# Later stacks behind the first row of maxima, and the products with the values two steps later, in a two-layer decoder

### What is the reference?

```python
# layer 0, causal; layer 1, full: queries, keys and values from x
att = softmax(mask(q @ k.T / 4), axis=-1)      # over the keys
y = (att @ v) @ W_proj.T + b_proj
# layer 1, cross: keys and values from ctx; the softmax runs over the queries
scores = einsum('bhqd,bhkd->bhqk', q, k) / 4
attn = softmax(scores, axis=2)                  # axis 2 is q
out = einsum('bhqk,bhkd->bhqd', attn, v) @ Wo + bo
```

### What does the change do?

In the schedule before the first slot, the stacks of groups 0 and 1 stay where they were. Those of groups 2 and 3 move behind the eight score products by query of group 0 and its row of maxima (`A`, `M`), and the four bias additions to the values (`V`) are put between them. In batches of the cross attention `PV` is issued two steps later: the first in a group at j = 6 instead of 4, and the last two and the copy of the output (`O`) at j = 2 and j = 4 of the next slot instead of 0 and 2. The output projections (`OUT`) stay at j = 5 and 7.

```diff
--- before.py
+++ after.py
@@ -109,6 +109,9 @@
     first = b == 0 and g == 0
     preps = {0: {3: 0, 4: 1, 6: 2, 7: 3}, 1: {1: 4, 3: 5, 4: 6, 6: 7}}.get(g, {})
     rests = {0: {7: 2}, 1: {0: 3, 2: 4, 4: 5}}.get(g, {})
+
+    late = 2 if kinds[b] == "cross" else 0
+    last_late = 2 if has_last and kinds[last[0]] == "cross" else 0
     for j in range(2 * NT):
         yield "S", b, g, j
         if first and maxima:
@@ -127,24 +130,26 @@
                 yield "STACK", b, NG - 1, 0
         if j % 2 and (j > 1 or has_last):
             yield "W", *((b, g) if j > 1 else last), (j - 3) // 2 % NT
-        if j == 0 and has_last:
+        if j < last_late and j == 0:
+            yield "PV", *last, NT - 3
+        if j == last_late and has_last:
             yield "PV", *last, NT - 2
         if j == 2:
             if g == 0 and nxt is not None:
                 yield "LN2", nxt, 0, 0
             if rows and not first:
                 yield "M", *rows, 0
-            if has_last:
-                yield "PV", *last, NT - 1
-                yield "O", *last, 0
+        if j == 2 + last_late and has_last:
+            yield "PV", *last, NT - 1
+            yield "O", *last, 0
         if j == 5 and rows and first:
             yield "M", *rows, 0
         if j == 3 and divides:
             yield "Z", *last, 0
         if j == 4 and divides and last[1] % 2:
             yield "N", *last, 0
-        if j >= 4 and j % 2 == 0:
-            yield "PV", b, g, (j - 4) // 2
+        if j >= 4 + late and j % 2 == 0:
+            yield "PV", b, g, (j - 4 - late) // 2
         if j in (5, 7) and has_last and last[1] % 2:
             yield "OUT", *last, (j - 5) // 2
         if nxt is not None and j in preps:
@@ -167,21 +172,26 @@
         yield "PREP", 0, use, 0
         if 2 <= use < 6:
             yield "LO", 0, use, 0
-        if use in (3, 5):
-            yield "STACK", 0, use - 3, 0
-            yield "STACK", 0, use - 2, 0
-    for g in range(NG):
-        yield "V", 0, g, 0
-    if kinds[0] != "cross":
-        for j in range(2 * NT):
-            yield "A", 0, 0, j
-        yield "M", 0, 0, 0
+        if use == 3:
+            yield "STACK", 0, 0, 0
+            yield "STACK", 0, 1, 0
+    yield "V", 0, 0, 0
+    for j in range(2 * NT):
+        yield "A", 0, 0, j
+    yield "M", 0, 0, 0
+    yield "STACK", 0, 2, 0
+    yield "V", 0, 1, 0
+    yield "STACK", 0, 3, 0
+    yield "V", 0, 2, 0
+    yield "V", 0, 3, 0
     for b in range(len(kinds)):
         for g in range(NG):
             yield from attention_slot(kinds, b, g)
 
     b, g = len(kinds) - 1, NG - 1
     yield "W", b, g, NT - 1
+    if kinds[b] == "cross":
+        yield "PV", b, g, NT - 3
     yield "PV", b, g, NT - 2
     yield "PV", b, g, NT - 1
     yield "O", b, g, 0
```

### Where does the old version spend its time?

The page is one execution under the profiler, slowest core; times in us unless marked ns, Lnnn a source line. Parts: engine busy times, 40 slices in busy tenths (PEclk is TensorE's granted clock), DMA queues, the critical chain, the costliest instruction groups (busy, mean ns, idle before and its releaser), DMA issues. The chain is left out here.

```text
span 1971.8 us, 32181 instructions
## 1 busy us (share of the span) xinstructions
PE 1569.6 (80%) x11072; PEld 1117.7 (57%) x11072; DVE 1191.7 (60%) x2003; ACT 932.7 (47%) x1745; POOL 609.2 (31%) x887
## 2 busy tenths in 40 slices
PE   4789986855969996378888977877760799999996
PEld 2455443555969996233333322322240799999996
DVE  3555553451458885377677467575743477787773
ACT  1344452121346663036546556466721466666662
POOL 5243420015004443624334343233015221222222
PEclk8799998956989998679999997676755899999998
DMA  5122211163058985434232222122015567777763
GB/s 142 25 52 51 49 34 33 53 168 112 28 155 235 232 232 127 117 77 96 45 80 60 61 41 52 34 55 40 9 44 174 158 202 213 219 204 201 210 193 80
DMA packets 211537, 216.56 MB, mean 110 GB/s; under 512 B 33393, under 2 KB 187378, under 8 KB 211346
## 3 DMA queue, kind: packets, MB, share of 16 engines
q1 hardware_dynamic: 176626, 175.10, 30.2%
q0 software_dynamic: 34752, 39.43, 11.3%
HBM read 139.48 MB, written 38.96 MB: 90 GB/s over the span
## 5 line engine op out<-in xcount | busy, mean ns | idle before, releaser
L638 ACT ACTIVATE l1a_sb_probs<-l1a_s_ps,l1a_sb_kmax 128x512 f32<-128x512 f32 x256 | 173.1, 684 | 95.9 <-issue 72.8
L1783 PE MATMUL l1m_xg_ps<-l1m_sb_xrows_hi,l1m_sb_hi 128*128 128x256 f32 x736 | 209.2, 284 | 1.4 <-DVE l1m_sb_xrows_lo L1705 1.4
L1783 PE MATMUL l1m_xg_ps<-l1m_sb_xrows_hi,l1m_sb_lo 128*128 128x256 f32 x736 | 208.9, 284 | 0.0
L1783 PE MATMUL l1m_xg_ps<-l1m_sb_xrows_lo,l1m_sb_hi 128*128 128x256 f32 x736 | 208.8, 284 | 0.0
L445 POOL DMA_DIRECT2D l1a_sb_kst<-l1a_sb_hi x256 | 125.5, 494 | 267.8 <-PE l1a_s_ps L758 236.3
L573 DVE TENSOR_REDUCE l1a_sb_kmax<-l1a_s_ps 128x2 f32<-128x1024 f32 x128 | 155.3, 1220 | 83.4 <-PE l1a_s_ps L758 83.3
L539 DVE TENSOR_REDUCE l1a_sb_mx<-l1a_s_ps 128x2 f32<-128x1024 f32 x128 | 154.1, 1219 | 75.2 <-PE l1a_s_ps L721 75.1
L1629 POOL DMA_INDIRECT sum_dram<-l1m_sb_xy,l1m_sb_xnote x46 | 79.8, 1734 | 322.5 <-DVE l1m_sb_xy L1755 315.5
L644 ACT ACTIVATE l1a_sb_probs<-l1a_s_ps 128x1024 f32<-128x1024 f32 x128 | 128.0, 1022 | 104.7 <-PE l1a_s_ps L758 104.5
L539 DVE TENSOR_REDUCE l0a_sb_mx<-l0a_s_ps 128x2 f32<-128x256 f32 (+3 forms) x128 | 103.4, 821 | 93.6 <-PE l0a_s_ps L732 92.2
L758 PEld LDWEIGHTS l1a_s_ps<-l1a_sb_qst,l1a_sb_kst 49*128 49x128 f32 (+1 forms) x512 | 51.6, 211 | 166.6 <-issue 102.6
(11 more groups left out here) (332 smaller groups left out, 4199.1 us busy)
## 6 DMA issues: line engine op xcount, KB each, us to landing
l1m_sb_raw<-in_l1m_w SPq DMA_DIRECT2D x184, 256.0 KB
l0m_sb_raw<-in_l0m_w SPq DMA_DIRECT2D x96, 256.0 KB
l1m_sb_raw<-in_l1m_w SPq DMA_DIRECT2D x23, 1024.0 KB
l0m_sb_raw<-in_l0m_w SPq DMA_DIRECT2D x24, 512.0 KB
l1a_sb_qst<-l1a_sb_hi SPq DMA_DIRECT2D x256, 32.0 KB, 2.3
l1a_sb_kst<-l1a_sb_hi POOLq DMA_DIRECT2D x256, 32.0 KB, 2.0
rows_dram<-const_blank SPq DMA_DIRECT2D x2, 2967.0 KB, 24.1
l0m_sb_xrows<-rows_dram SPq DMA_DIRECT2D x23, 258.0 KB, 4.2
```

Of the source, the lines that this page charges most:

```text
L638: ins = act.activation(probs[:, n % 8, e, :], at[:, e, :], ACT.Exp, bias=kmax[:, n % 4, e:e + 1], accum_out=zsum[:, n % 4, e:e + 1])
L1783: ins = pe.matmul(at, s, m, start=n == 0, stop=n == len(passes) - 1)
```

### How fast was the old version?

| | |
|---|---|
| median of 3 runs | 1979.07 us (1970.0 to 1981.77) |
| profiled execution | 1973.59 us, span 1971.8 us |
| PE / DVE / ACT / POOL busy | 80% / 60% / 47% / 31% |
| exponentials of the cross attention (L638) | 256, 684 ns each |
| key maxima of the cross attention (L573) | 128, 1220 ns each |
| products with values of the cross attention (L783) | of PE's waits before them, 47.4 us end with the scaled values (L591), 43.5 us with the exponentials |

### What was expected?

It took TensorE's wait for the maxima row in SyncE's queue and the cross attention's loop through VectorE as the bounds; 27 + 15 = 42 us, 1979 - 42 = 1937 us, range 1915 to 1958.

### Did it help?

New time over old: 0.9723, so faster.

The change takes 1917.68 us (median of four runs, 1916.56 to 1924.69) against 1978.67 us for the kernel before. The ratio on record is 0.9723, with a 95% interval of 0.9683 to 0.9762; the two medians alone divide to 0.969.

A forecast was written before the change was run, and what follows sets the result against it.

The forecast's parts named there:

- 15 for the cross attention: Cross attention: net gain counted at 15 us, after 32 us from the loop and 14 us against it.
- The start of each call: Before the first product by keys: maxima row leaves SyncE's queue earlier, 27 us over both calls, all on the path.
- The forecast terms were 14 and 13: Starts of the attention calls: first product by keys some 14 us earlier in the first, 13 counted in the second.
- The loop in the cross attention: Product, scores, maximum, scaling take 3.25 us for two steps; two steps later saves 0.5 us per pair, 32 us.
- The deduction of 14 us: Cross attention, step 5: TensorE waits for an exponential and the late output copy, some 2 us in each of seven slots.
- the batches which also prepare the next one gain less: Cross attention: batches also preparing the next one are held by the projection buffer and gain less; no separate size given.

### Why was the prediction right, and where it was off?

The kernel became faster for two independent reasons. With the new start alone (the stacks of groups 2 and 3 behind the first row of maxima, the cross attention as before) it took 1947.62 us, with the new cross attention alone 1941.92 us, against 1975.93 us for the kernel before in those runs: 28.3 and 34.0 us. Together they gave 61.0 us, from 1978.67 to 1917.68, where 42 were forecast, 27 for the start and 15 for the cross attention. The miss is in the cross attention, and the time lies only 2.7 us inside the fast end of the range; that it fell inside owes as much to the range's width as to the sum.

- **The start of each call, forecast at 27 us: borne out.** The row of maxima waited in SyncE's queue behind 24 query transfers that nobody needed yet. Moving only these 24 transfers, with GpSimd's order untouched, gave 1943.06 us, beside 1969.2 us for the kernel before in those runs; moving only GpSimd's key transfers and additions gave 1973.0 us, the time of before. In the trace the row leaves at 39.50 instead of 53.74 us and the first product by keys starts 13.8 us earlier; the second call gains 14.2 us up to its cross attention (24.9 less the 10.7 that it starts earlier). The forecast terms were 14 and 13. It missed a small loss: in the first call 2.6 of the 13.8 us are lost again, because GpSimd comes to the normalization of the next batch 4.5 us after its statistics. The loss comes with the earlier start and not with GpSimd's new order: with the query transfers alone moved, the products by keys of the first call again span 252.2 us, against 249.9 before and 252.6 after. The Trainium skill says in "DMA: Bandwidth & Descriptors", section "Issuing engines are not separate DMA queues", that issuing from several engines saves only the time to initiate a transfer, "which is usually small relative to the DMA itself". One issue took about 0.63 us here, about a quarter of the median of 2.3 us from issue to landing for layer 1's query stacks, so for one transfer the trace agrees; the 24 in a row held the row back for 14 us.

- **The loop in the cross attention, forecast at 0.5 us for each of 64 pairs of steps, 32 us before deductions: the mechanism is shown, its price is the term that was mis-sized.** A product with the values waited for values that VectorE scaled behind the key maximum of scores which TensorE issues only after the product before. When the scaling was moved two steps later together with the product, the loop came back at 3.25 us for two steps, TensorE waited 53.2 us for scaled values (47.4 before, 1.2 after the change), and the whole gain of the cross attention went: 1946.83 us, where the new start alone takes 1947.62. The distance between scaling and product is the main cause of this half of the gain. But the forecast priced every pair at 3.25 us, from rows in which TensorE had its full clock. At the lower clock the same loop took 4.42 us, here in the last batch of the kernel before:

```profile
1429.98 1.93 PE L783 MATMUL l1a_o_ps<-l1a_sb_probs,l1a_sb_vscaled 128*32 128x512 f32 x8 [1.50 <-DVE l1a_sb_vscaled L591]
...
1432.68 1.23 DVE L573 TENSOR_REDUCE l1a_sb_kmax<-l1a_s_ps 128x2 f32<-128x1024 f32 x1 [1.71 <-PE l1a_s_ps L758]
...
1434.40 1.94 PE L783 MATMUL l1a_o_ps<-l1a_sb_probs,l1a_sb_vscaled 128*32 128x512 f32 x8 [1.33 <-DVE l1a_sb_vscaled L591]
```

The windows of three pairs of before at 3.25 us, of two at 4.42, and of one pair after the change (start:end, length, busy time and instructions of PE, PEld, DVE, ACT and POOL, granted clock as a share of 2.4 GHz, DMA share, GB/s):

```profile
1398.11:1407.87 9.76, 5.21 (x37) 1.61 (x38) 8.01 (x13) 8.73 (x25) 0.00 (x0) 1.00 0.00 0
1429.98:1438.82 8.84, 5.75 (x23) 1.25 (x23) 5.19 (x8) 5.79 (x17) 0.00 (x0) 0.50 0.00 1
1357.89:1360.90 3.01, 3.01 (x15) 0.80 (x13) 2.03 (x5) 3.01 (x10) 0.00 (x0) 0.50 0.00 0
```

Of the 63 intervals between neighbouring products of before, 16 took 3.25 or 3.26 us and 20 took 4.37 to 4.42, all 20 with a product at the lower clock. After the change a pair without other work takes 2.6 to 3.2 us at the full clock, where the scores wait for the exponentials that free their buffers, and about 3.0 at the lower one, where TensorE has no idle time left (busy for 3.01 of 3.01 us above). So a pair saves some 0.3 us at the full clock, less than forecast, and some 1.4 at the lower one. In the four slots (a slot is four pairs) that hold neither an output projection nor preparation, the mean fell from 14.2 us before, or 15.1 with the new start alone, to 11.6: 0.6 to 0.9 us for each pair instead of 0.5.

- **The deduction of 14 us, some 2 us in each of seven slots where the copy of the output now comes just ahead of the projection: of the right size, its cause not shown.** The five slots that hold a projection and no preparation took 17.0 us on the mean before, 17.1 with the new start alone and 16.4 after. They gained 0.6 to 0.7 us, where the slots without a projection gained 2.6 to 3.5. But the forecast wait isn't shown to be the reason. In the trace of the change TensorE's weight loads of the projection waited 15.5 us for the copy; with the projection one step later they waited 1.6 us, and the time was 1918.37 us, against 1917.68. In its trace other waits had come in: 6.7 us of the next product for the copied output, and 12.3 us instead of 4.9 of the products for exponentials. No run has the late products with the copy in its old place, so what the late copy costs stays open.

- **That the batches which also prepare the next one gain less: not settled.** The second batch, which prepares, took 85.5 us before, 75.4 with the new start alone, whose cross attention is the same, and 76.0 after; the last, which doesn't, 62.1, 68.7 and 58.1. Which batch gained more depends on which of the two kernels with the old cross attention is taken. TensorE's mean clock in that second batch was 0.70 before and 0.84 with the new start alone.

So the cross attention was forecast at 15 us net and gave 34.0 in timed runs (22 to 26 in the traces, by which kernels are compared). By the slots, the sum was short because the price of the loop was read at the full clock alone.

The part that stays open is how much TensorE's clock gave by itself. In the cross attention its mean granted clock was 0.76 before and with the new start alone, 0.79 with the scaling late too, 0.81 after, 0.84 with the cross attention alone and 0.85 with the projection later. From before to after TensorE's busy time in the stretch fell by 6.5 us (232.4 to 225.9) and its idle time by 17.8 (75.3 to 57.5), so faster products are the smaller part of these 24.3 us. The idle time itself depends on the clock, as the two periods of the loop show, and no run holds the clock fixed.

### What carries over to other kernels?

When an engine issues DMAs in program order, sort its queue by when each transfer is needed: a small urgent one must not stand behind large ones that are wanted a stage later. In a software pipeline over several engines, a product that waits for a step which itself follows a result of TensorE's own next product closes a loop; look in the trace for one period that repeats with the same two waits, and put two steps between producer and consumer. Price such a loop from rows at each clock level that the trace shows, not from one row. A wait that a trace lists is not yet a cost: here taking 14 us of it away brought other waits and no time.

### What did the runs show of the hardware that was not expected?

TensorE's clock changed the price of the same products. Four products with the value weights took 2.07 us from 1245.21 in the trace of before, and 1.13 us from 1221.51 in the trace of after. The windows of these stretches, in the columns explained above, first of before:

```profile
1243.00:1245.20 2.20, 1.68 (x10) 0.48 (x10) 2.17 (x4) 1.40 (x5) 0.00 (x0) 0.99 0.01 1
1245.20:1250.40 5.20, 5.20 (x13) 2.88 (x12) 0.46 (x1) 1.45 (x4) 0.00 (x0) 0.50 0.00 0
```

and of after:

```profile
1219.00:1221.50 2.50, 1.25 (x10) 0.29 (x2) 2.43 (x5) 1.70 (x6) 0.00 (x0) 1.00 0.11 13
1221.50:1224.30 2.80, 2.80 (x13) 1.69 (x12) 0.46 (x1) 1.45 (x4) 0.00 (x0) 1.00 0.00 0
```

Before, the clock fell from 2.4 to 1.2 GHz just as a stretch of dense products began, after TensorE had been held between products, 0.66 us by an exponential and 0.37 us by VectorE; after the change it stayed at 2.4 GHz through the same work, although TensorE had been idle for half of the 2.5 us ahead of it. What a microsecond of waiting did to the clock can't be read from the stretch right ahead. The Trainium skill says in "TensorE: Matmul & The Clock Gate", section "What's actually happening", that the default state is throttled and that activity releases the throttle. The three kernels without the loop agree with it: in the cross attention TensorE is idle for 57.5 to 61.7 us and its mean clock is 0.81 to 0.85, against 73.3 to 80.1 us and 0.76 to 0.79 in the three with the loop. Within each three the order is not so; the most idle of all, with the scaling late too, has 0.79.
